# A decoder layer on eight cores: the 32x32 matmuls of the second merge alternate between tiles of the array

**Profile.** The page is one execution under the profiler, slowest core; times in us unless marked ns, Lnnn a source line. Parts: engine busy times, 40 slices in busy tenths (PEclk is TensorE's granted clock), DMA queues, the critical chain, the costliest instruction groups (busy, mean ns, idle before and its releaser), DMA issues. The chain is left out here.

```text
span 326.6 us, 8934 instructions; the slowest of 8 cores (310.0 to 326.6 us)
## 1 busy us (share of the span) xinstructions
PE 283.8 (87%) x3472; PEld 221.7 (68%) x3472; DVE 220.8 (68%) x572; ACT 168.6 (52%) x455; POOL 114.9 (35%) x301
## 2 busy tenths in 40 slices
PE   3954866569998999998999999979999998998884
PEld 1743445558876877887888788748887786885442
DVE  0197599667993999599569929971799424142684
ACT  1442497413872486268437825833477257332733
POOL 8023188056505550752375064507400750000000
PEclk9999799559999999999999999969999999699998
DMA  6219571282217414712552183138202211000000
GB/s 163 86 31 300 132 271 16 35 271 66 28 22 211 132 23 95 254 16 38 145 186 32 21 240 105 21 66 272 38 12 26 67 16 21 2 0 2 1 0 32
DMA packets 60074, 28.56 MB, mean 87 GB/s; under 512 B 40800, under 2 KB 55552, under 8 KB 60032
## 3 DMA queue, kind: packets, MB, share of 16 engines
q1 hardware_dynamic: 59440, 27.80, 31.5%
q10 hardware_dynamic: 592, 0.20, 0.4%
HBM read 25.72 MB, written 2.26 MB: 86 GB/s over the span
## 5 line engine op out<-in xcount | busy, mean ns | idle before, releaser
L995 DVE SCALAR_TENSOR_TENSOR conv<-bank,taps_w,conv 128x254 f32<-128x254 f32 (+2 forms) x192 | 77.0, 470 | 3.7 <-ACT conv L785 3.5
L469 PE MATMUL bank<-xT,w_in 128*128 128x256 f32 x256 | 65.9, 404 | 5.0 <-DMA w_in<-L_attn_W_qkvz 3.4
L424 POOL TENSOR_TENSOR prod<-blk,inv 64x15 f32<-64x15 f32 (+7 forms) x120 | 34.0, 284 | 100.6 <-DMA blk<-a_scratch 91.8
L469 PEld LDWEIGHTS bank<-xT,w_in 128*128 128x128 f32 x256 | 48.6, 199 | 13.8 <-DMA w_in<-L_attn_W_qkvz 3.6
L785 ACT ACTIVATE conv<-bank,taps_w 128x256 f32<-128x256 f32 x62 | 25.9, 468 | 42.5 <-PE bank L469 42.4
L474 PE MATMUL bank<-w_in,xT 128*128 128x512 f32 x64 | 34.4, 663 | 6.1 <-DVE conv L995 6.1
L426 POOL TENSOR_TENSOR inv<-inv,prod 64x15 f32<-64x15 f32 (+7 forms) x120 | 33.9, 283 | 9.4
L655 PE MATMUL bank<-wo,xgT 128*128 128x256 f32 x128 | 29.7, 385 | 0.3 <-ACT xgT L841 0.3
L798 ACT ACTIVATE mixed<-conv 128x512 f32<-128x512 f32 x32 | 20.0, 625 | 14.6 <-DVE conv L995 14.5
L655 PEld LDWEIGHTS bank<-wo,xgT 128*128 128x128 f32 x128 | 23.7, 190 | 3.7 <-ACT xgT L841 0.5
L399 POOL TENSOR_TENSOR diag<-ident,beta 128x1024 f32<-128x1024 f32 x8 | 15.2, 1896 | 28.4 <-DVE W L1005 26.1
(11 more groups left out here) (193 smaller groups left out, 511.2 us busy)
## 6 DMA issues: line engine op xcount, KB each, us to landing
w_in<-L_attn_W_qkvz SPq DMA_DIRECT2D x16, 512.0 KB, 6.8
w_in<-L_attn_W_qkvz SPq DMA_DIRECT2D x16, 256.0 KB, 3.8
egb<-eg_scratch SPq DMA_DIRECT2D x16, 256.0 KB, 6.8
wo<-L_attn_W_out SPq DMA_DIRECT2D x8, 512.0 KB, 8.0
a_scratch<-AT SPq DMA_DIRECT2D x32, 32.0 KB, 1.9
U<-u_scratch SPq DMA_DIRECT2D x32, 32.0 KB, 2.1
w2s<-L_ffn_w SPq DMA_DIRECT2D x1, 704.0 KB, 7.9
w1s<-L_ffn_w SPq DMA_DIRECT2D x1, 640.0 KB, 6.6
```

The lines of the kernel that those rows point to most:

```text
L424: pool.tensor_tensor(pr, col, row, ALU.mult).then_inc(inv_step, 1)
L469: last = nc.tensor.matmul(bank[j % 2][:, i * TOK:(i + 1) * TOK], w_in[f.par][:, k, tile_of(j, i), :], xT[:, k, :], start=(k == 0), stop=(k ...
L995: dve.scalar_tensor_tensor(out=z[:, seqs, s:T], in0=y[:, seqs, 0:T - s], scalar=taps_w[:, TAPS - 1 - s, ch:ch + 1], in1=z[:, seqs, s:T], o ...
```

**Timings so far.**

- time, median of 3 runs: 327.82 us (325.57 to 337.15)
- the profiled execution's own time: 328.32 us
- its span on the slowest core (core 6): 326.6 us
- spans of the eight cores: 310.0 to 326.6 us
- mean granted clock of core 6, of core 7: 0.943, 0.971
- PE (TensorE) busy: 283.8 us (87%)
- DVE (VectorE) busy: 220.8 us (68%)
- ACT (ScalarE) busy: 168.6 us (52%)
- POOL (GpSimd) busy: 114.9 us (35%)

**Computes.**

```python
def step(S, xs):
    q_t, k_t, v_t, g_t, beta_t = xs
    S = S * jnp.exp(g_t)[..., None, None]
    pred = jnp.einsum('bhk,bhkv->bhv', k_t, S)
    delta = (v_t - pred) * beta_t[..., None]
    S = S + jnp.einsum('bhk,bhv->bhkv', k_t, delta)
    o_t = jnp.einsum('bhk,bhkv->bhv', q_t, S)
    return (S, o_t)
...
x = x * jax.lax.rsqrt(var + EPS) * (1.0 + norm_weight)
return x.reshape(b_, t_, VALUE_DIM) @ W_out
...
x = _layernorm(x + _L0_attn_ref(x, ...), axis=-1)
x = _layernorm(x + _L0_xattn_ref(x, ctx_2048, mask_BxS2_bk0), axis=-1)
x = _layernorm(x + _L0_ffn_ref(x, L0_ffn_w1, L0_ffn_w2, L0_ffn_w3), axis=-1)
```

**Modification.** Three groups of matmuls are issued in another order, and one signal is given later. In x32 the loop over the units is now the outer one, so that consecutive matmuls go to the tile at array rows 0 to 31, columns 32 to 63 and to the tile at rows 64 to 95, columns 96 to 127 in turn. In merge32 the three runs of eight (one for T, two for U) become one loop over the units with the three in turn: (rows 32 to 63, columns 32 to 63), (rows 96 to 127, columns 64 to 95), (rows 32 to 63, columns 0 to 31). The signal `t_done`, for which VectorE waits before it copies T, was given after the first run and now stands at the eighth unit's T product. Number, shape and operands of the matmuls are unchanged.

```diff
--- before.py
+++ after.py
@@ -563,9 +563,9 @@
                 if b.it == STEPS - 1:
                     idle_turns(4)
                 pe.wait_ge(t0_set, b.it + 1)
-                for q in (0, 2):
-                    rows, low = slice(q * Q, (q + 1) * Q), slice((q + 1) * Q, (q + 2) * Q)
-                    for i in range(HB):
+                for i in range(HB):
+                    for q in (0, 2):
+                        rows, low = slice(q * Q, (q + 1) * Q), slice((q + 1) * Q, (q + 2) * Q)
                         last = nc.tensor.matmul(bank[5][low, i * Q:(i + 1) * Q], AT[b.par][rows, i, low], T64[rows, i, 0:Q],
                                                 start=True, stop=True)
                 last.then_inc(x_done, 1)
@@ -578,17 +578,16 @@
                 if b.it == STEPS - 1:
                     idle_turns(2)
                 pe.wait_ge(xm_done, 3 * b.it + 2)
-                low = slice(Q, 2 * Q)
+                first, low, third, fourth = (slice(q * Q, (q + 1) * Q) for q in range(NQ))
                 for i in range(HB):
-                    last = nc.tensor.matmul(bank[7][low, i * Q:(i + 1) * Q], U[b.par][low, i, low], X32[low, i, :],
-                                            start=True, stop=True)
-                last.then_inc(t_done, 1)
-                for q in (0, 2):
-                    rows, low = slice(q * Q, (q + 1) * Q), slice((q + 1) * Q, (q + 2) * Q)
-                    for i in range(HB):
-                        last = nc.tensor.matmul(bank[7][rows, i * Q:(i + 1) * Q], X32[low, i, :], U[b.par][low, i, low],
-                                                start=True, stop=True)
-                last.then_inc(u_done, 1)
+                    inverse = nc.tensor.matmul(bank[7][low, i * Q:(i + 1) * Q], U[b.par][low, i, low], X32[low, i, :],
+                                               start=True, stop=True)
+                    nc.tensor.matmul(bank[7][third, i * Q:(i + 1) * Q], X32[fourth, i, :], U[b.par][fourth, i, fourth],
+                                     start=True, stop=True)
+                    turned = nc.tensor.matmul(bank[7][first, i * Q:(i + 1) * Q], X32[low, i, :], U[b.par][low, i, low],
+                                              start=True, stop=True)
+                inverse.then_inc(t_done, 1)
+                turned.then_inc(u_done, 1)
 
             def x64(b):
```

**After the run.** Change in run time: -1.1%.

| | before | after |
|---|---|---|
| time, median of 14 runs | 329.51 us (325.57 to 348.10) | 325.75 us (321.93 to 340.42) |
| ratio, 95% interval | | 0.9885 [0.9839, 0.9932] |
| PE busy on the slowest core (core 6, core 0) | 283.8 us | 273.1 us |

The kernel is faster by 1.15%, about 3.8 us. The forecast was 6.8 us (from 327.8 to 321.0).

A forecast was written before the change was run, and what follows sets the result against it. The prediction took TensorE to set the pace from the second step to the seventh. 327.8 - 7.8 (six steps) - 0.5 (x32 in the last step) + 1.5 (returning waits) = 321.0 us, range 314 to 328.

The forecast's parts named there:

- Tiles of the array work side by side: In x32 and merge32: each instruction holds its tile some 32 to 40 ns while other tiles can go on.
- The saving of a step: x32 gives back 0.6 us and merge32 0.7, so 1.3 us a step and 7.8 us over six steps.
- What comes back: TensorE's waits on the chain from the AT blocks through GpSimd and DRAM, as in merge16_t for U: 1.5 us taken off.
- The forecast's way to a slower kernel: Tighter steps meet more waits, each letting the clock fall; three more such would give 337 us; chance of slower 0.05.

**Why the prediction was right in direction and too large in size.**

**Tiles of the array work side by side: right.** The forecast was that a tile is held for 32 to 40 ns by each of its instructions while other tiles go on. After the change the 32 instructions of x32 take 0.69 us instead of 1.09, and the 48 of merge32 take 0.70 instead of 1.50. That two of merge32's three tiles share rows of the array cost nothing that can be seen: its 48 instructions start within 0.51 us, 11 ns apart, as those of merge16_t do over three tiles on different rows. The Trainium skill, TensorEngine Tiling (Array Packing), Key Properties, says that tiles operate independently and can load weights and multiply in parallel; the trace agrees, by these numbers.

**The saving of a step: right as a sum, each term off.** 0.6 us was forecast for x32 and 0.7 for merge32; they gave 0.40 and 0.80. The forecast had held merge32 back to 0.7 us for the shared rows, and it went to 0.63. The 0.6 came from the one step on the slowest core in which x32 took 1.37 us to the next work. In nearly all other steps it took 1.02: that step had a stall of 0.23 us between its weight loads, which I read as part of the work. Over steps 1 to 7 the two stages save 8.4 us, where the forecast counted 8.3 before what comes back.

**What comes back: 1.5 us was forecast, 4.2 us was found.** This is the step that failed and the main cause of the small gain: half of the freed time turned into waits of TensorE, 10.7 us a core instead of 6.5, while the time fell by 3.8 us (ratio 0.9885 [0.9839, 0.9932]). The forecast had taken off 1.5 us for waits for U and T16, the chain through GpSimd and DRAM, and nothing for w_in, xgT and, in step 6, T. The parts, as means over the cores (steps are counted from 0):

- 2.2 us: the projection behind merge32 waits for w_in (3.29 us instead of 1.10). SyncE issues this load only when the AT blocks have been stored to DRAM, so its arrival is tied to VectorE's AT blocks and not to how fast TensorE merges. On core 7 from the first store of the AT blocks to the projection it was 10.4 us before (142.70 to 153.07) and 10.5 after (143.24 to 153.77), although merge32 had become 0.8 us shorter and x32 0.4 us. Over all cores and steps 1 to 5 the weights for this projection had landed 10.0 us after the first store before and 10.1 us after, while TensorE needs 10.4 us before and 9.4 after over the same stretch where it waits for nothing. In steps 1 to 4 of the kernel before they were there only 0.5 us ahead of TensorE (mean of the cores; 2.3 in step 5), and the change brings TensorE 0.92 us forward. The trace of the kernel before had this wait at 2.15 us in step 0, which the forecast used for step 0 alone, and at 1.23 us in step 1 of the same core; I didn't ask how much earlier than TensorE the weights came in the other steps. Core 7 had been lucky before (0.9 to 1.3 us ahead in steps 1 to 4); after, the weights came later on it, and it waited 0.35 to 0.89 us in four of the steps 1 to 5.
- 1.1 us: out_proj waits 0.2 us in each of steps 1 to 6 for ScalarE's copy of xgT, which runs beside x32. Of x32's 0.40 us only about 0.13 was on the path. With x32 alone in the new order this wait is there on every core.
- 1.0 us: in steps 6 and 7 no projection stands between merge32 and x64, and x64 waits 0.5 us for VectorE's copy of T, whose signal now comes at the end of merge32. I had seen this for the last step (from merge16_t to x64 5.19 us before on every core; after 4.56 on three, 4.67 to 5.09 on four and 7.17 on one) and overlooked step 6.
- 0.4 us: T16 and U, which come from GpSimd through DRAM. This is the part that the forecast had priced at 1.5.
- 0.3 us: gaps before x32 for which the profile names no releaser. Against these parts stand 0.8 us that became shorter, the waits for VectorE's L and ScalarE's silu_z.

**Would the gain be whole if w_in were there?** My theory after the result said yes, and that is only partly so. With the loads of w_in for steps 2 to 7 left out, two of the five rounds from step 1 to step 6 are 0.85 and 0.99 us shorter with the new order than with the old, the whole gain; over all five it is 3.1 us of 4.6, and waits for T16, U and silu_z and gaps without a releaser take the rest. With the loads issued ahead of the AT blocks the wait for w_in is zero too, but the kernel takes 1.08 times the time before, because the blocks' stores start 3.4 us later, need 3.8 us longer to be read back, and TensorE waits 23.3 us for T16. So w_in is the wait that shows, and others are close behind it, the round from AT through DRAM and GpSimd to T16 among them: in step 3 of the kernel before T16 was only 0.4 us ahead. That other waits take part of the place of the removed one is shown; how the times of the two orders compare without loads is not settled by these runs (mean spans of 316.2 and 314.2 us, with standard errors of 0.9 and 1.0).

**The clock.** The forecast's way to a slower kernel was more falls of the clock. On core 7 the granted clock was 0.971 before and 0.967 after, and from 80 to 240 us it was 1.00 in both: a core without falls in this stretch shows the new waits in full, so they aren't a matter of the clock. The two profiles do differ in falls: from 80 to 240 us one core was below 1.00 before (0.98) and four after (0.96 to 0.99). Over the runs that the ratios use this doesn't show: their mean granted clock is 0.957 with the change, and 0.953 and 0.958 for the kernel before in the two sets of runs beside the experiments. So these runs don't show that the change itself lowers the clock.

The Trainium skill, TensorEngine Tiling (Array Packing), PSUM Bottleneck, says that tiling speeds up TensorE but not the emptying of PSUM. The waits for xgT and T are of this kind: the copies have kept their length (0.42 us for T, 0.59 for xgT), and now end behind the matmuls. The larger wait, for w_in, is not of this kind.

**What to carry to other kernels.**

Small matmuls that go to one tile of the array in a row can be issued in turn with those of other tiles, and it is worth looking for a neighbour stage of the same shape that already does: its time for each instruction prices the change well. Before counting the saving for every step, take each producer that TensorE meets right after the shortened stage (a load, a copy on another engine, a signal that moved) and read by how much it is ahead; no visible wait means only that it is ahead, and here w_in was by 0.5 us in most steps, less than the 0.92 us saved. A load that comes late because it stands behind small transfers in the queue shouldn't simply be moved ahead of them: it holds the issuing engine while they wait, and the small transfers may be the tighter chain.

**What the runs showed of the hardware.**

Two tiles that share array rows ran side by side as well as tiles that share none: merge32's 48 instructions, with two of its three tiles on rows 32 to 63, start 11 ns apart on average, as in merge16_t over three tiles on different rows. In x32 over two tiles it is 16 ns. Either way a tile gets an instruction every 32 ns; with one tile in a row it was 28 to 29 ns (merge32 and x32 before). Loads of 1.5 MB of w_in and 0.5 MB of egb issued just ahead of four stores of 32 KB stretched the time until these could be read back from 4.7 to 8.3 us, and from 4.2 to 8.0 us as a mean over the cores.
